# The last batch's feed-forward part: all its rows in two groups with a factor per row, instead of the gathered half

## The edit

Batches 0 to 6 go on as they were. The last batch is no longer gathered: no scatter to `sel`, no reload, no row numbers, no indirect stores. Its 1024 normalised rows go through the feed-forward part as two groups of 512, read from `R` where they stand, so there are nine groups instead of eight. The rank is compared with 511 in place, and the router weight is multiplied by the result, which gives each row a factor (`kept`) that is zero for rows outside the choice. The result is written over the base in `R`, and each group goes out by one plain store of 256 KB; the base store of the last batch is gone. The order of the last groups becomes that of the middle ones.

```diff
+NG = NXS + NH
@@ sync: loads and stores
-            store_base(B - 1)
-            for b in range(NXS, B):
-                load_sel(b)
+            for h in range(NH):
+                ts = slice(h * TH, (h + 1) * TH)
+                sp.wait_ge(O_ok, TH * (NXS + h + 1))
+                sp.dma_start(out_v[B - 1][:, ts], R[:, 1, ts, D:2 * D]).then_inc(last_out, 16)
@@ gpsimd
-                    row_numbers(B - 1, 1)
                     rows_by_rank(B - 2, 0, 1)
                 rows_home(b, q)
-                if b == 1:
-                    rows_by_rank(B - 1, 1, 0)
-                if b == 2:
-                    rows_by_rank(B - 1, 1, 1)
-            over_batches(pool, ffn_step)
+            for b in range(NXS):
+                ffn_step(b, b % 2, b == 0, False)
@@ scalar
-                if last:
-                    update(b - 1, 1 - q)
                 gelu(b, q, 0)
...
-                if 0 < b < B - 2:
+                if not first and not last:
                     hi_of_sel(b + 1, 1 - q)
...
-                if not first and not last:
+                if not first:
                     update(b - 1, 1 - q)
                 gelu(b, q, 3)
-                if b == B - 2:
-                    hi_of_sel(b + 1, 1 - q)
-            over_batches(act, ffn_step)
-            update(B - 1, 1)
+            over_groups(ffn_step)
+            update(NG - 1, (NG - 1) % 2)
@@ vector
+            def kept_weights():
+                b = B - 1
+                dve.wait_ge(rank_ok, T * B)
+                TT(acc[:, 1, :], acc[:, 1, :], acc[:, 2, :], ALU.add).then_inc(sum_ok, 1)
+                dve.wait_ge(sum_ok, NH * b + 1)
+                TT(rankF[:, :], acc[:, 0, :], acc[:, 1, :], ALU.add).then_inc(place_ok, 1)
+                dve.wait_ge(place_ok, 1)
+                STT(kept[:, :], rankF[:, :], float(KEEP), R[:, 1, :, R_W], ALU.is_lt, ALU.mult).then_inc(kept_ok, 1)
+            def last_rows(b, h):
+                wait(dve, yb_ps, b, 1, 1)
+                dve.wait_ge(base_ok, B)
+                dve.wait_ge(kept_ok, 1)
+                for c in range(TH):
+                    t = h * TH + c
+                    base = R[:, 1, t, D:2 * D]
+                    STT(base, M0[:, c * P:(c + 1) * P], kept[:, t:t + 1], base, ALU.mult, ALU.add).then_inc(O_ok, 1)
...
+                if b >= NXS:
+                    last_rows(b, b - NXS)
+                    return
...
-                if b == 3:
-                    indices(B - 1, 1, 0)
...
                 if b == 4:
-                    indices(B - 1, 1, 1)
-                if b == B - 2:
-                    lo_of_sel(b + 1, 1 - q)
+                    kept_weights()
@@ tensor
+                    rows = Xs[:, b, c, 0:D] if b < NXS else R[:, 1, (b - NXS) * TH + c, 0:D]
+                    i = TR(D0[:, c * P:(c + 1) * P], rows, ident)
...
                 for j in range(HT):
-                    if last:
-                        if j == 0:
-                            for k in range(LU):
-                                up(b, q, k)
-                            update_back(b - 1, 1 - q)
-                        if j == 1:
-                            up(b, q, HT - 1)
-                    elif j == 0:
+                    if j == 0:
                         up(b, q, HT - 1)
-                    elif b < B - 2 and not (first and j == 1):
+                    elif not last and not (first and j == 1):
                         up(b + 1, 1 - q, j - 1)
                     down(b, q, j)
...
-                    if j == 1 and not first and not last:
+                    if j == 1 and not first:
                         update_back(b - 1, 1 - q)
-                    if j == HT - 1 and b + 2 < B - 1:
+                    if j == HT - 1 and b + 2 < NG:
                         sel_to_features(b + 2)
-                    if b == B - 2 and j == 2:
-                        sel_to_features(B - 1)
```

More of the change, by code:

```diff
@@ L239, in build @@
         acc = sb("acc", [P, 3, T])
+        rankF, kept = sb("rankF", [P, T]), sb("kept", [P, T])
         wv = sb("wv", [P, T])
@@ L242, in build @@
         ridx = sb("ridx", [P, 2, T], U32)
-        sel = [nc.dram_tensor(f"sel{b}", (HALF, ROW), F32).ap() for b in range(B)]
+        sel = [nc.dram_tensor(f"sel{b}", (HALF, ROW), F32).ap() for b in range(NXS)]
         N_PARAM = 10
@@ L301, in build @@
         out_done = [sem("out_done0"), sem("out_done1")]
+        place_ok, kept_ok, last_out = sem("place_ok"), sem("kept_ok"), sem("last_out")
         up_banks = (C0, C1, D1)
@@ L318, in over_batches, with over_groups @@
                 step(b, b % 2, b == 0, b == B - 1)
+        def over_groups(step):
+            for b in range(NG):
+                step(b, b % 2, b == 0, b == NG - 1)
         def tile(h, k):
@@ L418, in load_sel @@
                 if b == 0:
[L419 to L425, removed]
+                    sp.wait_ge(blank_out, 16 * NXS)
+                sp.dma_start(Xs[:, b, :, :], sel[b].rearrange("(c p) r -> p c r", p=P)).then_inc(
+                    sel_in[b], 16)
             for h, landed in ((0, x0_in), (1, x_in[0])):
@@ L441, in _ @@
             sp.wait_ge(blank_ok, 2)
-            for b in range(B):
+            for b in range(NXS):
                 sp.dma_start(sel[b][HALF - 1:HALF, :], blank[:, :]).then_inc(blank_out, 16)
@@ L457, in _ @@
                 load_sel(b)
-            store_base(B - 1)
-            for b in range(NXS, B):
-                load_sel(b)
+            for h in range(NH):
+                ts = slice(h * TH, (h + 1) * TH)
+                sp.wait_ge(O_ok, TH * (NXS + h + 1))
+                sp.dma_start(out_v[B - 1][:, ts], R[:, 1, ts, D:2 * D]).then_inc(last_out, 16)
             for q in range(2):
-                sp.wait_ge(base_out[q], 16 * (B // 2))
-                sp.wait_ge(out_done[q], 16 * TH * (B // 2))
+                sp.wait_ge(base_out[q], 16 * ((NXS + 1 - q) // 2))
+                sp.wait_ge(out_done[q], 16 * TH * ((NXS + 1 - q) // 2))
+            sp.wait_ge(last_out, 16 * NH)
         @block.gpsimd
@@ L572, in rows_home @@
                     pool.wait_ge(O_ok, TH * b + c + 1)
-                    at = Xs[:, b % NXS, c, R_AT:R_AT + 1].bitcast(U32)
+                    at = Xs[:, b, c, R_AT:R_AT + 1].bitcast(U32)
                     nc.gpsimd.indirect_dma_start(
@@ L1248, in updated_rows @@
                 for c in range(TH):
-                    xs = Xs[:, b % NXS, c, :]
+                    xs = Xs[:, b, c, :]
                     STT(O[:, p, c, :], M0[:, c * P:(c + 1) * P], xs[:, R_W:R_W + 1], xs[:, D:2 * D], ALU.mult,
@@ L1290, in ffn_step @@
                     mean_and_variance(1, stats2, T * B)
-                elif b < B - 2:
+                elif not last:
                     lo_of_sel(b + 1, 1 - q)
@@ L1310, in ffn_step @@
                 if b == 4:
-                    indices(B - 1, 1, 1)
-                if b == B - 2:
-                    lo_of_sel(b + 1, 1 - q)
-            over_batches(dve, ffn_step)
-            updated_rows(B - 1, 1)
+                    kept_weights()
+            over_groups(ffn_step)
+            updated_rows(NG - 1, (NG - 1) % 2)
         @block.tensor
@@ L1536, in sel_to_features @@
             def sel_to_features(b):
-                pe.wait_ge(sel_in[b % NXS], 16 * (b // NXS + 1))
+                if b < NXS:
+                    pe.wait_ge(sel_in[b], 16)
+                else:
+                    pe.wait_ge(xn2_ok, B)
                 if b == 0:
@@ L1541, in sel_to_features @@
                 for c in range(TH):
-                    i = TR(D0[:, c * P:(c + 1) * P], Xs[:, b % NXS, c, 0:D], ident)
+                    rows = Xs[:, b, c, 0:D] if b < NXS else R[:, 1, (b - NXS) * TH + c, 0:D]
+                    i = TR(D0[:, c * P:(c + 1) * P], rows, ident)
                 i.then_inc(t_ps, 1)
@@ L1613, in ffn_step @@
                         row_of_weights(B - 1, 1, 1, M1)
-            over_batches(pe, ffn_step)
-            update_back(B - 1, 1)
+            over_groups(ffn_step)
+            update_back(NG - 1, (NG - 1) % 2)
 def kernel(**inputs):
```

## The program it belongs to

```python
x = x + gnn(layernorm(x), adj, ...)            # convolutions, adjacency, gated update
# then x = x + ffn(layernorm(x), ...), with
weights = einsum('bsd,do->bso', x, wr)[..., 0] + br
_, idx  = top_k(weights, k)                     # k = 512
sel_idx = idx[:, :k - 1]                        # 511 rows
sel     = take_along_axis(x, sel_idx[:, :, None], axis=1)
h       = gelu(einsum('bkd,dh->bkh', sel, w1) + b1)
y       = einsum('bkh,hd->bkd', h, w2) + b2
y       = y * w_sel[..., None]                  # the router weight of the row
processed = zeros_like(x).at[batch_idx, sel_idx].set(y)
ffn     = processed + x
```

## Baseline

| | before |
|---|---|
| median of 3 runs | 583.39 us (582.86 to 583.49) |
| the profiled execution | 582.93 us, span 581.1 us, granted clock 0.983 |
| TensorE (PE) busy | 537.1 us, 92% of the span |
| VectorE (DVE) busy | 481.0 us, 83% |
| ScalarE (ACT) busy | 350.3 us, 60% |
| GpSimd (POOL) busy | 278.9 us, 48% |

### Its profile

How to read it: one execution, slowest core, us unless ns; L and a number is a source line. 1 busy time by engine, 2 the same in 40 slices (tenths; PEclk the granted TensorE clock), 3 DMA queues, 4 the chain that set the end, 5 groups by cost and what they waited for, 6 DMA issues and landing times. The chain is left out here.

```text
span 581.1 us, 8982 instructions
## 1 busy us (share of the span) xinstructions
PE 537.1 (92%) x2928; PEld 412.4 (71%) x2928; DVE 481.0 (83%) x1060; ACT 350.3 (60%) x607; POOL 278.9 (48%) x360
## 2 busy tenths in 40 slices
PE   2799999999999999999999999999999989799960
PEld 2696689668966897689768976798679857566630
DVE  5896569689998999899989999899889987979320
ACT  3655666765676577648674857585748463564430
POOL 3522243523358235824582447344724462467773
PEclk9799999999999999999999999999999999999995
DMA  8440510072007400650056002700180017122210
GB/s 276 185 147 2 218 72 2 0 269 94 2 1 229 171 2 1 194 206 1 1 155 243 1 2 76 288 1 1 57 306 1 0 52 237 41 75 71 77 60 27
DMA packets 34381, 55.84 MB, mean 96 GB/s; under 512 B 2322, under 2 KB 23845, under 8 KB 34208
## 3 DMA queue, kind: packets, MB, share of 16 engines
q1 hardware_dynamic: 30240, 48.95, 24.4%
q0 software_dynamic: 4096, 6.33, 3.2%
HBM read 44.74 MB, written 14.75 MB: 102 GB/s over the span
## 5 line engine op out<-in xcount | busy, mean ns | idle before, releaser
L767 ACT ACTIVATE tr<-D 128x512 f32<-128x512 f32 x128 | 76.2, 596 | 78.6 <-PE D L1441 76.7
L1441 PE MATMUL D<-V,U 128*128 128x512 f32 x128 | 89.3, 698 | 0.5 <-DMA adjb<-in_adj 0.5
L1447 PEld LDWEIGHTS M<-cst,adjb 128*128 128x128 f32 x512 | 63.8, 141 | 35.2 <-issue 22.0
L1447 PE MATMUL M<-cst,adjb 128*128 128x128 f32 x512 | 76.8, 272 | 0.3 <-DVE tz L1093 0.3
L563 POOL DMA_INDIRECT sel<-R,ridx x64 | 64.8, 1012 | 20.1 <-issue 17.0
L1470 PE MATMUL N<-tz,msgF 128*128 128x512 f32 x128 | 64.2, 593 | 0.0
L1470 PE MATMUL N<-ga,msgF 128*128 128x512 f32 x128 | 64.2, 593 | 0.0
L1325 PE MATMUL C<-zR,wc 128*128 128x256 f32 x208 | 60.6, 291 | 0.0
L1326 PE MATMUL C<-zR,wc 128*128 128x256 f32 x208 | 58.7, 282 | 0.0
L1327 PE MATMUL C<-zR,wc 128*128 128x256 f32 x208 | 58.7, 282 | 0.0
L1123 DVE TENSOR_SCALAR_CACHE_REDUCE junk<-W,R 128x1024 bf16<-128x1024 f32 (+3 forms) x64 | 51.7, 808 | 5.8 <-ACT W L729 5.8
(11 more groups left out here) (232 smaller groups left out, 1509.9 us busy)
## 6 DMA issues: line engine op xcount, KB each, us to landing
adjb<-in_adj SPq DMA_DIRECT2D x7, 4096.0 KB, 14.1
adjb<-sel SPq DMA_DIRECT2D x8, 516.0 KB, 4.8
out<-R SPq DMA_DIRECT2D x8, 512.0 KB, 3.4
xall<-in_x SPq DMA_DIRECT2D x7, 512.0 KB, 5.5
adjb<-in_adj SPq DMA_DIRECT2D x1, 3072.0 KB, 16.9
R<-in_conv_w SPq DMA_DIRECT2D x1, 1088.0 KB, 7.8
adjb<-in_adj SPq DMA_DIRECT2D x1, 1024.0 KB, 4.9
sel<-R,ridx POOLq DMA_INDIRECT x64
```

The source lines that it names most:

```text
L767: nc.scalar.activation(E[:, u % NE, :], Db[u % NH][:, :], ACT.Exp, scale=-1.0).then_inc(exp_ok, 1)
L1441: MM(Db[h][:, :], U[:, t * P:(t + 1) * P], V[:, half(h)], start=True, stop=True).then_inc(d_ps, 1)
L1447: i = TR(Mb[h][:, k * P:(k + 1) * P], adjb[:, h * TH + k, t * P:(t + 1) * P], ident)
```

## Timing with the edit

The kernel now needs 1.3% less time.

| | before | after |
|---|---|---|
| median | 583.43 us (582.86 to 583.49, 4 runs) | 575.45 us (575.32 to 575.97, 4 runs) |
| the profiled execution | 582.93 us, span 581.1 us | 575.97 us, span 574.2 us |
| TensorE (PE) busy | 537.1 us | 545.1 us |
| GpSimd (POOL) busy | 278.9 us | 267.4 us |

The ratio is 0.9867, with a 95% interval from 0.985 to 0.9884: the kernel became 8.0 us faster. The profiled execution of after is the slowest of its four; the other three have spans of 573.4 to 573.6 us.

What follows compares the result with a forecast made beforehand. TensorE was taken to set the pace: 5.5 us more for the ninth group less 6.0 us of tail gave -0.5 us, perhaps a little more, the rest staying; forecast 582.7 us, 8 times in 10 between 581.2 and 585.0.

Steps and rivals of the forecast that it cites:

- The step that failed: Kernel's end: what follows the last landing, about 7 us to the span's end, stays as before.
- The ninth group: Feed-forward part on TensorE: one more group of 512 rows, kept at 7.2 us a group, so TensorE ends later.
- the last step: TensorE, to the last group: lacks three up-projection matmuls of 0.23 and 0.45 us of transposes; its transposes stand at 566.0.
- the projections ended: TensorE's last down-projections: end near 568.1 us against 562.64 before, 5.5 us later.
- The tail: Last rows to landing: 8.9 us with indirect stores before, 2.9 us with one plain 256 KB store, 6.0 us less.
- the forecast half microsecond: Sum at the last landing: 5.5 us later on TensorE less 6.0 us of tail, -0.5 us.
- The way in which the kernel was to become slower: Ninth group: VectorE's or ScalarE's in-order work opens 0.3 to 0.5 us gaps a group; end near 585.2 us; slower 0.22.

## Review

### Why the prediction was wrong

The forecast was 582.7 us, 0.7 us faster, in a range from 581.2 to 585.0 us; the change made the kernel 8.0 us faster, 583.43 to 575.45 us. The sign was right, but the range was not, and most of the gain came from something that the forecast held constant.

**The main cause.** In the kernel before, the end was set by GpSimd's (POOL's) closing drain, the instruction that each engine has ahead of the barrier that closes the kernel. It ended at 580.9 us, 7.9 us behind POOL's last instruction, though every store had landed by 574.5. The change takes the last rows off POOL: its last instruction ends at 566.99 in place of 572.97, and the 6.9 us from there to the end of its drain run while TensorE and VectorE finish and the plain stores land. So the drain's end moved from 580.9 to 573.9, by 7.0 us, and the spans of the two profiled executions by 6.9; the 8.0 us are between the medians of the runs. That this is what moved the time was shown from both sides. Adding to the changed kernel (575.45 us) one unused addition of 1.03 us on POOL behind the last row result, no transfer and over before the last store had landed, took it to 581.17 us; one late indirect store took it to 582.33 us. Giving the kernel before nothing but one plain store for its last group in place of POOL's last four indirect ones, with all the gathering kept, took it from 583.19 to 577.67 us (those rows then lie at other places of the output, so it leaves their placing out).

**The step that failed** is the sentence that what follows the last landing, about 7 us to the span's end, stays. It took a gap between the last landing and the span's end for a fixed cost of ending a kernel, and so summed up the path through TensorE and the last landing, which was not the path that ended last. In the changed kernel the gap is 0.6 us (573.6 to 574.2). The 7 us belonged to POOL alone, and the trace of the kernel before had it: POOL's drain ends at 580.9, the drains of ScalarE, TensorE's weight queue and VectorE take 0.7 to 1.1 us and are over by 565.4, and SyncE's takes 7 ns, at 574.5, after which SyncE waited 6.6 us at the barrier. The Trainium skill (VectorE: DVE Perf Modes, The DRAIN you can't avoid) puts the drains of the runtime's own preamble and postamble at about 12 ns on all five engines. The closing drains here stand at a line of the kernel; SyncE's 7 ns is near that figure, POOL's is far from it, and the measurement decides.

**The terms that held.** The ninth group was said to run at 7.2 us on TensorE, and the last step, which lacks some of the work, at 6.1: the transposes of consecutive groups came 7.23, 7.22 and 5.97 us apart, and the projections ended at 568.65 where 568.1 had been forecast. The tail was said to need 2.9 us from the last rows to the landing of the plain store; it took 2.3 us (571.30 to 573.6). By these terms alone the last landing moves from 574.2 to 573.6, the forecast half microsecond. It came out so closely because two small misses cancel: the projections' end moved by 6.0 us where 5.5 had been forecast, and the tail shrank by 6.6 us where 6.0 had been. The way in which the kernel was to become slower, gaps of 0.3 to 0.5 us a group from VectorE's or ScalarE's order, did not come.

**How the terms pair.** The ninth group and the plain stores together gave 8.0 us. The ninth group without the plain stores (the last 1024 rows by eight indirect stores on POOL) was slower than before, 587.35 us against 583.19, since POOL then had four more stores and ended at 577.65. The plain store without the ninth group gave 5.5 us. The changed kernel is 2.2 us faster than that one, 1.7 us by the spans of the two profiles: POOL's last instruction ends 1.1 us earlier, and the drain's end is 0.7 us closer behind it. That this comes from the scatters which POOL no longer has to issue is likely, but was not tried by itself. The ninth group's 6.0 us on TensorE do not show in the time, because the last landing that they lead to, at 573.6, comes no later than the drain's end.

**Where the gain stops.** Leaving out POOL's last four stores in the changed kernel (so 512 rows of one batch are not brought home) ended POOL 7.9 us earlier again and left the time at 575.53 us. In the changed kernel the drain's end and SyncE, with the last landing behind it, come together at 573.9. So a further gain has to come from the path through TensorE and the last plain store, and POOL then has to finish earlier too: with its last four stores left out its drain ended at 565.8.

**What stays open.** Why the drain is 6.7 to 7.1 us behind an isolated last instruction or a row of four stores, and 7.6 to 7.9 us in the three kernels with a longer row of stores, was not separated. The 7 us are not the price of every drain of POOL: in the kernel before, POOL also has a drain at the barrier that opens the kernel (line 1624), behind four short memsets and before any transfer, and it takes 0.172 us. What POOL does in between that makes the closing one long is not known; no kernel was tried in which POOL does no transfer at all. Nor was a wait on POOL tried with no instruction behind it.

### What to carry to other kernels

Look at the closing instructions of every engine before calling the stretch behind the last store a constant: compare the end of each drain (start plus duration) with the end of its engine's last instruction, and see who comes last at the barrier. Here the kernel's end was the later of the last landing and POOL's last instruction plus 6.7 to 7.9 us. Where a trace shows the same, give the last work to the other engines and to plain stores, so that POOL has finished 7 to 8 us ahead of the last landing. Once it has, finishing POOL earlier still gains nothing (575.53 against 575.45 us).

### What the runs showed of the hardware

- POOL's closing drain ended 6.7 to 7.9 us behind POOL's last instruction in one profile each of seven kernels, behind indirect stores and behind a plain addition alike (7.0 us behind the addition). POOL's drain at the opening barrier, before any transfer, took 0.172 us. The other engines' closing drains took between 7 ns and 1.2 us.
- The profiler's interval of an indirect store is not its landing: 0.97 us of record, a landing 2.2 to 2.3 us after the issue. The Trainium skill (Perfetto Trace Analysis, DMA Instruction — SWDGE (GPSIMD)) says that the interval ends when the descriptors are generated and not when the data has moved; the trace agrees. Neither number holds the 7 us that POOL needed behind its last instruction.
